# Interleaving the two groups' attention and cutting ternary weights by tiles in an 8-core transformer layer

### What is the reference?

```python
def layer(x):                       # x: 64 x 96 x 512, split in q, k, v of 32 channels
    h = tok(x)                      # softmax(q^T k / sqrt(32)) v, over 512 positions
    h = h + attn(layernorm(h))      # 16 heads, 4 kv heads, head 128, sequence 32, rms norm, rope
    h = h + ffn(layernorm(h))
    return h

def quantize(w):                    # ternary weights, the scale is a mean over all of w
    return clip(round(w / (mean(abs(w)) + 1e-8)), -1, 1)

def ffn(x):                         # w1, w2: 1408 x 512, w3: 512 x 1408
    x1, x2 = x @ quantize(w1).T, x @ quantize(w2).T
    return (sigmoid(x1) * x2) @ quantize(w3).T
```

### What does the change do?

The projection of v, the context and the output product of the two groups are interleaved on TensorE; `output` is cut in three functions (high by high, low context, low weights), the low weights behind the low context for group 0 and ahead of it for group 1. The banks that VectorE reads are assigned by group and no longer in rotation; the total of w1 goes to a bank of the other ring. The ternary weights are cut in chunks of 4, 3, 2 and 2 tiles where all were equal, w1 and w2 are laid out tile by tile, and the clips of w1 and w2 alternate, some of them behind the first gates. The low part of chunk 6 goes from VectorE to GpSimd, that of chunk 9 from GpSimd to VectorE. The last inversion of the rms is split by heads.

```diff
-FFN_CHUNKS = 4
-CHUNK = KD * FF // FFN_CHUNKS
+FFN_TILES = (0, 4, 7, 9, 11)
+FFN_CHUNKS = len(FFN_TILES) - 1
...
+CLIPS = tuple((w, c) for w, c in ((0, 0), (1, 0), (0, 1), (1, 1), (0, 2), (1, 2), (0, 3), (1, 3), (2, 0), (2, 1), (2, 2), (2, 3)))
+MEAN_SQUARES = ((0, 0, KV), (1, 0, KV), (0, KV, KV + HEADS), (1, KV, HEADS), (1, HEADS, KV + HEADS))
...
+DVE_BANK = {("scores", 0): 0, ("scores", 1): 1, ("out", 0): 0, ("x2", 0): 0, ("out", 1): 1, ("x2", 1): 1}
+DVE_AFTER = {("out", 0): ("scores", 0), ("x2", 0): ("out", 0), ("out", 1): ("scores", 1), ("x2", 1): ("out", 1)}
...
-    entries += [("proj", n, NPROJ - 1) for n in range(NG)]
-    entries += [("ctx", n, b) for n in range(NG) for b in range(GB)]
+    for n in range(NG):
+        entries += [("proj", n, NPROJ - 1)] + [("ctx", n, b) for b in range(GB)]
...
-                sp.wait_ge(tern_done, c + 1)
+                sp.wait_ge(tern_done, clipped(0, c))
...
             add_rope(1, 1)
             add_rope(0, 4)
-            inv_rms_q(0)
+            inv_rms(2)
             add_rope(1, 2)
             add_rope(1, 3)
+            inv_rms(3)
             add_rope(1, 4)
-            inv_rms_q(1)
-            w_low(9)
+            inv_rms(4)
+            w_low(6)
...
             square(1, 3)
             take_turned(1, 0)
-            abs_sum(0, 2)
+            w_high(7)
             exponentials(0)
+            square(1, 4)
             take_turned(1, 1)
-            square(1, 4)
-            abs_sum(0, 3)
             take_turned(1, 2)
-            w_high(7)
             take_v(0)
+            w_high(8)
             take_turned(1, 3)
-            w_high(8)
-            take_v(1)
             for b in range(GB - len(DVE_CTX)):
                 context_high(0, b)
             take_turned(1, 4)
             w_high(9)
-            abs_sum(1, 0)
+            abs_sum(0, 2)
+            abs_sum(0, 3)
             exponentials(1)
-            for c in range(1, FFN_CHUNKS):
+            take_v(1)
+            for c in range(2):
                 abs_sum(1, c)
             for b in range(GB - len(DVE_CTX)):
                 context_high(1, b)
-            for c in range(FFN_CHUNKS):
-                if c == 2:
-                    x2_high(0)
-                abs_sum(2, c)
+            for c in range(2, FFN_CHUNKS):
+                abs_sum(1, c)
+            x2_high(0)
+            abs_sum(2, 0)
             tanh(0)
             x2_high(1)
             hidden_high(0)
-            for s in range(1, len(GATES)):
+            abs_sum(2, 1)
+            tanh(1)
+            hidden_high(1)
+            abs_sum(2, 2)
+            abs_sum(2, 3)
+            for s in range(2, len(GATES)):
                 tanh(s)
                 hidden_high(s)
...
-            w_low(6)
-            w_low(7)
-            w_low(8)
-            invert_gamma(0)
             context_tops(0)
             for b in range(GB):
                 context_low(0, b)
-            clip(0, 0)
             take_scores(1)
+            w_low(7)
             finish_probs(1)
-            clip(0, 1)
+            w_low(8)
             context_tops(1)
-            take_out(0)
-            invert_gamma(1)
+            w_low(9)
             for b in range(GB):
                 context_low(1, b)
+            invert_gamma(0)
+            take_out(0)
+            clip(0, 0)
             apply_norm(2, h2[0][:, :], x2n[:, :], x2n_done)
+            invert_gamma(1)
+            clip(1, 0)
+            x2_low(0)
+            clip(0, 1)
+            take_out(1)
+            dve.wait_ge(dring_full, dring["x2", 0] + 1)
+            clip(1, 1)
+            apply_norm(3, h2[1][:, :], x2n[:, :], x2n_done)
             clip(0, 2)
-            clip(0, 3)
-            clip(1, 0)
-            clip(1, 1)
-            x2_low(0)
-            clip(1, 2)
-            clip(1, 3)
-            take_out(1)
-            dve.wait_ge(dring_full, dring["x2", 0] + 1)
-            apply_norm(3, h2[1][:, :], x2n[:, :], x2n_done)
-            invert_gamma(2)
             x2_low(1)
             gate(0)
             hidden_low(0)
+            clip(1, 2)
+            clip(0, 3)
+            clip(1, 3)
+            gate(1)
+            hidden_low(1)
+            invert_gamma(2)
             clip(2, 0)
+            gate(2)
+            hidden_low(2)
             clip(2, 1)
-            for s in range(1, len(GATES)):
+            clip(2, 2)
+            gate(3)
+            hidden_low(3)
+            clip(2, 3)
+            for s in range(4, len(GATES)):
                 gate(s)
                 hidden_low(s)
-                if s in (1, 4):
-                    clip(2, 2 + s // 4)
...
-            def output(n):
-                bank = enter_dve("out", n)
-                last = bring["ctx", n, GB - 1]
-                pe.wait_ge(act_read, read_by_act(last))
-                pe.wait_ge(ctx_topped, len(DVE_CTX) * (n + 1))
-                for u in range(HEADS):
+            def output_high(n, units):
+                bank = DVEB[DVE_BANK["out", n]]
+                if units[0] == 0:
+                    enter_dve("out", n)
+                    pe.wait_ge(act_read, read_by_act(bring["ctx", n, GB - 1]))
+                    pe.wait_ge(ctx_topped, len(DVE_CTX) * (n + 1))
+                for u in units:
                     j, k = NPROJ + u // KD, u % KD
                     if n == 0 and k == 0:
+                        pe.wait_ge(w_high_done, j + 1)
+                    high, low = parts(j, k)
+                    nc.tensor.matmul(bank[:, :], ch[n][:, u, :], high, start=(u == 0), stop=False)
+            def output_context_low(n, done):
+                bank = DVEB[DVE_BANK["out", n]]
+                pe.wait_ge(dve_read, read_by_dve(bring["ctx", n, GB - 1]))
+                for u in range(HEADS):
+                    high, low = parts(NPROJ + u // KD, u % KD)
+                    ins = nc.tensor.matmul(bank[:, :], cl[n][:, u, :], high, start=False, stop=done and u == HEADS - 1)
+                if done:
+                    ins.then_inc(dring_full, 1)
+            def output_weight_low(n, units, done):
+                bank = DVEB[DVE_BANK["out", n]]
+                for u in units:
+                    j, k = NPROJ + u // KD, u % KD
+                    if k == 0:
                         pe.wait_ge(w_split[j], 1)
                     high, low = parts(j, k)
-                    nc.tensor.matmul(bank[:, :], ch[n][:, u, :], high, start=(u == 0), stop=False)
-                    nc.tensor.matmul(bank[:, :], ch[n][:, u, :], low, start=False, stop=False)
-                if n == 1:
-                    turn_x2(0)
-                pe.wait_ge(dve_read, read_by_dve(last))
-                for u in range(HEADS):
-                    high, low = parts(NPROJ + u // KD, u % KD)
-                    ins = nc.tensor.matmul(bank[:, :], cl[n][:, u, :], high, start=False, stop=(u == HEADS - 1))
-                ins.then_inc(dring_full, 1)
+                    ins = nc.tensor.matmul(bank[:, :], ch[n][:, u, :], low, start=False, stop=done and u == HEADS - 1)
+                if done:
+                    ins.then_inc(dring_full, 1)
             def total_gamma(w):
                 pe.wait_ge(abs_summed, FFN_CHUNKS * (w + 1))
-                if w == 0:
-                    bank, done = enter_dve("gamma", w), dring_full
-                else:
-                    pe.wait_ge(ring_read, len(ring))
-                    bank, done = ACTB[w % ACT_BANKS], gamma_full
-                nc.tensor.matmul(bank[:, 0:FFN_CHUNKS], ones[:, :], fsum[:, w, :], start=True, stop=True).then_inc(done, 1)
...
+                pe.wait_ge(tern_done, clipped(1, chunk_of(f1 - 1)))
                 if s == 0:
-                    pe.wait_ge(tern_done, 2 * FFN_CHUNKS)
...
             turn(1, 3)
+            weigh_values(0)
+            turn(1, 4)
+            output_high(0, range(0, HEADS // 2))
+            scores(1)
+            output_high(0, range(HEADS // 2, HEADS))
             project(1, NPROJ - 1)
             total_gamma(0)
-            weigh_values(0)
-            turn(1, 4)
-            scores(1)
-            output(0)
+            output_context_low(0, False)
             weigh_values(1)
+            output_weight_low(0, range(0, HEADS // 2), False)
+            output_high(1, range(HEADS))
+            output_weight_low(0, range(HEADS // 2, HEADS), True)
             total_gamma(1)
-            output(1)
+            output_weight_low(1, range(HEADS), False)
+            turn_x2(0)
+            output_context_low(1, True)
             up(0)
-            for s in range(1, len(GATES)):
+            up(1)
+            up(2)
+            total_gamma(2)
+            for s in range(3, len(GATES)):
```

More of the change, by code:

```diff
@@ L80, in dve_ring @@
 def dve_ring():
-    entries = [("scores", 0), ("gamma", 0), ("scores", 1), ("out", 0), ("x2", 0), ("out", 1), ("x2", 1)]
+    entries = [("scores", 0), ("scores", 1), ("out", 0), ("x2", 0), ("out", 1), ("x2", 1)]
     return {e: n for n, e in enumerate(entries)}
```

(92 more changed lines are left out.)

### What does the profiler show before the change?

The page is one execution under the profiler, slowest core; times in us unless marked ns, Lnnn a source line. Parts: engine busy times, 40 slices in busy tenths (PEclk is TensorE's granted clock), DMA queues, the critical chain, the costliest instruction groups (busy, mean ns, idle before and its releaser), DMA issues.

```text
span 169.4 us, 2481 instructions; the slowest of 8 cores (166.9 to 169.4 us)
## 1 busy us (share of the span) xinstructions
PE 143.2 (85%) x898; PEld 98.2 (58%) x898; DVE 125.8 (74%) x205; ACT 93.4 (55%) x200; POOL 82.2 (49%) x54
## 2 busy tenths in 40 slices
PE   0336998999988998999999756996699998999992
PEld 0203554443322886788778654884578697889440
DVE  0559779875689989765589999998998867866311
ACT  3344669975767728796977949009630542252100
POOL 8039989997772887996953596800100010000000
PEclk9999999999999999999999969999659999999999
DMA  4999989910080899496676997040508300000011
GB/s 140 223 213 187 180 211 336 323 68 2 0 246 2 252 234 282 167 271 224 209 244 199 258 283 241 0 160 11 174 2 234 106 0 4 0 0 4 0 62 62
DMA packets 5788, 24.62 MB, mean 145 GB/s; under 512 B 784, under 2 KB 912, under 8 KB 4496
## 3 DMA queue, kind: packets, MB, share of 16 engines
q1 hardware_dynamic: 5488, 23.94, 49.4%
q10 hardware_dynamic: 288, 0.52, 1.7%
HBM read 22.36 MB, written 0.52 MB: 135 GB/s over the span
## 4 chain that ended last, share of the span: by engine, by line
PE 50%; DVE 21%; ACT 9%; DMA 7%; POOL 6%; issue 4%; SPq 1%; DVEq 0%; POOLq 0%
DMA qk_thrice<-in_qk_thrice 7%; PE act_ring L920 6%; PE proj L1066 6%; PE proj L1067 5%; DVE w_lo L667 5%; PE proj L904 3%; PE tok_den L1018 3%; ACT exps L434 3%; PE proj L969 3%; PE tok_den L1019 3%; PE act_ring L1081 3%; PE act_ring L1080 3%; PE proj L971 3%; PE proj L970 3%; POOL w_lo L360 3%
## 5 line engine op out<-in xcount | busy, mean ns | idle before, releaser
L602 DVE TENSOR_REDUCE tok_den<-proj 128x1 f32<-128x512 f32 x32 | 20.5, 692 | 7.3 <-PE proj L904 7.3
L434 ACT ACTIVATE exps<-act_ring 128x512 f32<-128x512 f32 x32 | 18.4, 597 | 8.7 <-PE act_ring L920 8.1
L969 PE MATMUL proj<-w_hi,x_hi 128*128 128x512 f32 x48 | 19.8, 412 | 1.2 <-issue 0.7
L667 DVE TENSOR_TENSOR w_lo<-w_raw,w_hi 128x2048 fp32r<-128x2048 f32 x8 | 20.7, 2604 | 0.0
L1066 PE MATMUL proj<-x_hi,ternary 128*128 128x128 f16 (+1 forms) x120 | 19.7, 244 | 1.1 <-issue 0.6
L904 PE MATMUL proj<-qk_parts 96*128 96x512 f32 x32 | 13.1, 512 | 8.6 <-DVE qk_parts L779 6.8
L1067 PE MATMUL proj<-x_lo,ternary 128*128 128x128 f16 (+1 forms) x120 | 19.6, 244 | 0.0
L971 PE MATMUL proj<-w_hi,x_lo 128*128 128x512 f32 x48 | 19.0, 395 | 0.0
L970 PE MATMUL proj<-w_lo,x_hi 128*128 128x512 f32 x48 | 18.9, 394 | 0.0
L469 ACT ACTIVATE ternary<-ffn_raw 128x1408 f16<-128x1408 f32 x12 | 16.6, 1381 | 3.8 <-DMA ffn_raw<-in_w_ffn 3.8
L355 POOL TENSOR_TENSOR rstd<-var,minus_half 128x1 f32<-128x1 f32 x4 | 4.6, 1161 | 28.3 <-DVE var L624 28.3
(11 more groups left out here) (127 smaller groups left out, 314.9 us busy)
## 6 DMA issues: line engine op xcount, KB each, us to landing
w_raw<-in_w_attn SPq DMA_DIRECT2D x10, 1024.0 KB, 5.7
ffn_raw<-in_w_ffn SPq DMA_DIRECT2D x12, 704.0 KB, 9.8
qk_thrice<-in_qk_thrice SPq DMA_DIRECT2D x4, 384.0 KB, 8.6
qk_raw<-in_qk SPq DMA_DIRECT2D x1, 512.0 KB, 6.1
qk_parts<-qk_high SPq DMA_DIRECT2D x2, 256.0 KB, 7.4
qk_parts<-qk_high ACTq DMA_DIRECT2D x2, 256.0 KB, 8.7
qk_parts<-qk_raw SPq DMA_DIRECT2D x2, 256.0 KB, 4.2
v_t<-in_v_t SPq DMA_DIRECT2D x2, 256.0 KB, 8.6
```

The lines of the kernel that those rows point to most:

```text
L434: nc.scalar.activation(exp_tile(m, i)[:, :], bank[:, :], ACT.Exp, scale=TOK_SCALE).then_inc(ring_read, 1)
L602: ins = nc.vector.reduce_max(row_max[:, m, 2 * half + i:2 * half + i + 1], PB[2 * half + i][:, :], AX.X)
L667: nc.vector.tensor_tensor(w_lo[s][:, :], w_raw[s][:, :], w_hi[s][:, :].bitcast(FP32), ALU.subtract).then_inc(w_split[j], 1)
L969: nc.tensor.matmul(bank[:, :], xh[n][:, k, :], high, start=(k == 0), stop=False)
```

### What were the times without the change?

| | before |
|---|---|
| time, median of 3 runs | 170.65 us (170.62 to 171.13) |
| span of the profiled execution, slowest core | 169.4 us (cores 166.9 to 169.4) |
| TensorE matmul busy | 143.2 us (85%) |
| VectorE busy | 125.8 us (74%) |
| ScalarE busy | 93.4 us (55%) |
| GpSimd busy | 82.2 us (49%) |
| the chain that ended last, by engine | TensorE 50%, VectorE 21%, ScalarE 9%, DMA 7%, GpSimd 6% |

### Did it help?

New time over old: 1.010, so slower.

The kernel after takes 172.61 us (median) against 170.89 us for the kernel before in the same comparison, a ratio of 1.010 with a 95% interval of 1.0075 to 1.0126: 1.7 us slower. The kernels sometimes fall in a second, slower state (one execution of four here, 182.17 us, and one of ten of the kernel with the early holes filled, 181.19 us), and the ratios leave such executions out. The span of the profiled execution is 170.8 us on the slowest core, core 7.

What follows compares the result with a forecast made beforehand. VectorE was to become the limit, with most of the 8 us gained at up(0) lost waiting for w3's scale. Sum: 170.65 - 0.7 (down's start) - 0.3 (shorter seams) = 169.6 us, range 166.2 to 172.8.

Steps and rivals of the forecast that it cites:

- the start of the down products: TensorE's first down product, down(0), was to start at about 156 us against 156.7 before, taking 0.7 us off.
- shorter seams between the up steps: On TensorE, the seams between the up steps were to get shorter, taking 0.3 us off the sum.
- the in-order wait for w3's scale: TensorE and VectorE wait for w3's scale, total_gamma(2) ahead of up(3); most of the 8 us is given back there.
- the hole-filling: Interleaving the groups fills TensorE's holes between 115.9 and 120.6 us; up(0) some 7 to 8 us earlier, about 128.
- the end of the clip that frees the last quarter's buffer: On VectorE, clip(0, 3), which frees the buffer for w3's last quarter, comes behind gate(0), at about 138 us.
- a load of 4 us: Loading w3's last quarter after clip(0, 3): 4.6 us before, 4 for a smaller piece.
- the scale at 144: After the load, the sum of magnitudes (1.2 us) and the scale (0.8) put w3's scale at about 144 us.
- 28 us from up(0) to the down products: up(0) at about 128 us, down(0) at about 156, after 5.8 us of w3 clips and three gate rounds of about 2.05.
- the strongest way to slower: TensorE's clock falls to 0.50 in the scale wait, up(3) takes 3 us more, end about 172.5; slower overall had chance 0.36.
- VectorE as the new limit: VectorE, busy 4.58 of 4.70 and 5.62 of 5.80 us in the stretches with TensorE's holes, takes over as the limit.
- The clip that stood beside GpSimd's low part: On VectorE, ahead of the first gate: this clip, 3.43 us where another takes 0.95, gets 2.5 us cheaper.

### Why was the prediction wrong?

The forecast was 169.6 us, with 166.2 to 172.8 as the range, faster as the likelier side; measured were 172.61 us, 1.0% slower. The direction was wrong.

**The step that failed: the start of the down products.** The sum took 0.7 us off for an earlier start of the down products (156 against 156.7 us) and 0.3 us for shorter seams between the up steps. On the slowest core the start moved the other way, from 156.54 to 157.98 us, 1.4 us later: two falls of TensorE's clock lie ahead of it, and the sum had both at nothing. The seams lie ahead of the down products too, so they could not count again, and the rest took 12.87 us after and 12.86 before.

**The main cause of the outcome is the in-order wait for w3's scale.** The forecast had this wait, but not that it would make the kernel slower. The interleaving did its work: on seven of eight cores the first up product came 41.3 us behind the first transposition of scores, where it had been 48.3 to 49.5. But the stretch from there to the first down product grew from 20.85 to between 28.1 and 29.4 us and took all of it back. The total of w3's magnitudes stood in TensorE's list ahead of up(3), and the inversion of the scale in VectorE's ahead of the third gate; neither up(3) nor the gate needs the scale. TensorE stood idle for 3.61 us and ran the next 27 matmuls at half clock. With only the scale and its clips moved behind work that can go without it, the kernel took 168.96 us, 3.65 less and 1.1% faster than before. It is not all that the change lost there: with the scale moved, the way from the first up product to the end is still 4.5 to 5.3 us longer than before.

**Right: the hole-filling, and where it would be lost.** The forecast had up(0) at about 128 us (128.80 measured), the end of the clip that frees the last quarter's buffer at 138 (139.35), a load of 4 us (3.65), the scale at 144 (145.38) and the down products at 156. On the slowest core they started at 157.98, on the other seven between 153.7 and 157.1. The forecast's 28 us from up(0) to the down products is what was measured with the clock kept up in the wait: 28.05 to 28.45. That up(0) came so near to 128 was partly luck: without its early fall of the clock this core would have been there about 2.5 us sooner (43.86 us against 41.3), so the gain from the filled holes was set too low and a loss was missing, and the two nearly cancel.

**Wrong: the clock in that wait was kept up in the likeliest case.** The forecast named the fall to half clock as the strongest way to slower, with 172.5 us, and took it out of the sum. In the profile it came: the granted clock of the slowest core was 0.50 from 143.54 to 150.36 us, the end of the 3.61 us of idle time and the work behind it (two of the other cores had it for 3.4 us only), as it had been in the kernel before behind a stretch with 1.60 us of work in 4.70. up(3) took 6.3 us instead of 3.5, near the 3 us more that the forecast named. What reached the end was smaller, though: with 15 matmuls that nobody reads in the wait the clock stayed at 1.00 and the kernel took 171.81 us, only 0.8 us less, as a gate and the low part behind it then held TensorE for 0.98 and 0.72 us. The level is one of two that the Trainium skill names for this engine (TensorE: Matmul & The Clock Gate, Part 1: The HAM clock gate), 1.2 GHz when it has been idle and 2.4 GHz when busy; the trace agrees, since matmuls of 256 columns started every 0.21 us at 0.50 and every 0.11 us at 1.00. That the forecast's 172.5 us for this case lies so near the measured 172.61 is luck: it gave the whole loss to this fall, and most of it came from another.

**Missing: the early fall on the slowest core.** The forecast read one core and let every core stand for it. Before, VectorE had been the limit from 95 to 103 us, busy for 7.94 of 8.00 us with three low parts of weights in a row, and a slow TensorE there cost little: all eight cores fell to 0.50 for 3.4 to 10.2 us, starting between 97.6 and 104.8, and the core with 6.8 us of it (core 6) still had the shortest way to the up products, 48.3 us. The change took that work out of the way, and TensorE went into the output product right behind two holes of 1.8 and 1.0 us. In the profiled execution core 7 fell to 0.50 between the two holes, stayed there for 6.8 us, reached the up products 2.5 us later than the others, and set the time with a span of 170.8 us; the next one had 169.9. With the last clip of w1 and a sum of magnitudes moved ahead, two other cores did the same, 2.4 us late. With ten matmuls in these holes no core fell, and the kernel took 170.92 us, 1.7 less. That is the largest missing term of the sum. With the 0.8 us of the clock in the later wait it would make 2.5 of the 3.0 us between forecast and measurement, if the two add. They seem to add only in part: in three of the ten executions with the wait filled every core's mean clock was 0.99 or more, too high for the early fall, and they took 170.62 to 171.08 us, 1.5 to 2.0 less than 172.61. Of what is left 0.2 us is the kernel before, 170.89 us in this comparison and 170.65 in the forecast; the other 0.8 to 1.2 us has no run of its own.

**VectorE as the new limit: half right.** Its work did set the end of the clip chain and held TensorE for 1.46 us inside up(0), but behind the wait for the scale, with the clock fallen, TensorE was busy without a break from 144.20 to the end. There VectorE showed as the limit only where the clock was held up: by waits of 0.98 and 0.72 us with the wait filled, and by waits of up to 0.9 us with the scale moved.

**A gain that did come.** The clip that stood beside GpSimd's low part took 3.43 us for 1408 columns before; after, the low part is no longer beside it and a clip of 2048 columns takes 1.28. The forecast counted 2.5 us for it. The Trainium skill says in GPSIMD Engine Reference (section Key points) that the two engines share their interfaces to SBUF, and that GpSimd contends with a VectorE instruction that has two SBUF inputs or runs in a 2-port performance mode. The trace agrees as far as the long clip stood beside a low part of GpSimd (104.74 to 109.37 us) and ended soon after it, at 110.12; in which mode the clip ran no row shows, and no run isolated it.

### What carries over to other kernels?

An engine's list is a queue: a step whose input is late blocks every step behind it, so put it behind the work that can go without it, on every engine that waits for the same value; here this was worth 3.65 us with not one instruction less. When a change fills the idle time of a matmul engine up to one late value, count the wait with the half clock behind it, and look at what the second engine does in that time before giving the clock the whole blame. On eight cores the slowest sets the time: read every core's clock, since a fall that hits one to three cores of eight is enough; here it marked five of six executions.

### What did the runs show of the hardware?

The granted clock can fall behind a short hole, and on some cores only. In the kernel after, there is a hole of 1.7 to 1.8 us, then 1.8 us of small matmuls, then a hole of 1.0 us. Core 7 fell to 0.50 during the small matmuls, 1.6 us after the first hole, and stayed there for 6.8 us, while seven cores with the same holes stayed at 1.00. With the last clip of w1 and a sum of magnitudes moved ahead, cores 1 and 4 fell 0.3 us after the first hole, for 6.8 us too, and six did not. In the six executions with w3's scale moved later, five had one to three cores at a mean clock of 0.98 and the others at 0.998 or more; those cores' spans were 166.6 to 168.3 us, the others' 163.5 to 166.3. Where in the span the clock fell is on record only for the profiled executions; a fall of 6.8 us to half clock makes a mean of 0.98 over such a span. In each of the four kernels in which the wait for w3's scale is shortened, moved or filled, every execution with a core at 0.98 took longer than every one without: 168.45 us and more against 167.65 with the scale moved, 171.56 and more against 170.62 to 171.08 with the wait filled. Ten matmuls of 0.23 us each in the holes removed it from every core of the profiled execution, though one of four executions with the same fillers and the scale moved still had one such core.
